# Moving normalisation, bias and residual work off VectorE in a fused audio-tower kernel

**Trace summary.** One profiled execution on the slowest core, in us unless ns is written; L12 is line 12 of the kernel. 1 busy time (PEld: TensorE's weight loads), 2 busy tenths in 40 slices (PEclk: granted clock), 3 DMA queues, 4 the chain that ended last, 5 costly groups with the idle time before them and its releaser, 6 DMA issues.

```text
span 1468.7 us, 25444 instructions
## 1 busy us (share of the span) xinstructions
PE 1097.2 (75%) x7659; PEld 898.3 (61%) x7659; DVE 1034.7 (70%) x6127; ACT 615.1 (42%) x1517; POOL 706.2 (48%) x839
## 2 busy tenths in 40 slices
PE   3655677587667887888767878978877879889882
PEld 1333444464445766776656657766757779878782
DVE  2259967996898769977897699869787688743000
ACT  1122113241423445555443355545435457646451
POOL 1034024302456356135577763237477757566733
PEclk8556557685758898998797989998788989999987
DMA  4400000000003224322214432233135544666682
GB/s 120 143 0 12 1 1 1 11 2 1 1 12 118 73 73 117 112 88 73 80 53 134 121 96 69 95 116 109 37 91 165 168 143 147 213 194 214 198 277 81
DMA packets 96657, 137.94 MB, mean 94 GB/s; under 512 B 9285, under 2 KB 71176, under 8 KB 96520
## 3 DMA queue, kind: packets, MB, share of 16 engines
q0 software_dynamic: 30336, 100.85, 22.0%
q1 hardware_dynamic: 66184, 35.47, 8.5%
HBM read 112.76 MB, written 23.53 MB: 93 GB/s over the span
## 4 chain that ended last, share of the span: by engine, by line
DVE 38%; PE 25%; POOL 15%; issue 11%; DMA 6%; ACT 4%; SPq 1%; DVEq 0%; POOLq 0%; ACTq 0%
PE bank L572 22%; POOL xs_dram L1133 5%; PE bank L576 4%; DVE idx L1561 3%; POOL gbuf L1119 3%; DVE top L1554 3%; DVE idx L1582 2%; POOL wbuf L1143 2%; DVE sc L1568 2%; DVE hot L1644 2%; DVE hot L1651 2%; DVE otile L1791 2%; DMA xin<-in_x_dram 2%; DVE cand L1614 2%; DVE cand L1603 2%
## 5 line engine op out<-in xcount | busy, mean ns | idle before, releaser
L1339 ACT ACTIVATE hid<-bank,wbuf 128x128 f32<-128x128 f32 x672 | 191.8, 370 | 122.5 <-PE bank L572 121.7
L1143 POOL DMA_INDIRECT wbuf<-in_c_experts_dram,wrow x168 | 176.0, 1048 | 71.1 <-PE bank L572 36.2
L572 PE MATMUL bank<-wbuf,hid 128*128 128x128 f32 x1344 | 198.7, 295 | 15.1 <-ACT hid L1339 11.2
L572 PEld LDWEIGHTS bank<-wbuf,hid 128*128 128x128 f32 x1344 | 180.4, 207 | 34.3 <-ACT hid L1339 26.2
L572 PE MATMUL bank<-xTs,wbuf 128*128 128x128 f32 x1344 | 194.8, 292 | 6.8 <-DMA wbuf<-in_c_experts_dram,wrow 4.9
L572 PEld LDWEIGHTS bank<-xTs,wbuf 128*128 128x128 f32 x1344 | 180.4, 207 | 12.3 <-issue 7.1
L1119 POOL DMA_INDIRECT gbuf<-ys_dram,slot x96 | 95.7, 997 | 50.0 <-issue 40.4
L1133 POOL DMA_INDIRECT xs_dram<-xtok,slot x96 | 100.9, 1052 | 36.3 <-issue 27.7
L1791 DVE SCALAR_TENSOR_TENSOR otile<-gbuf,wk,otile 128x128 f32<-128x128 f32 (+1 forms) x96 | 30.0, 367 | 112.7 <-DMA gbuf<-ys_dram,slot 111.9
L1108 POOL TENSOR_TENSOR cw_<-cw_,zr 128x432 f32<-128x432 f32 (+1 forms) x24 | 30.6, 1276 | 148.0 <-DVE zr L1626 147.9
L576 PE MATMUL bank<-ident,qc 128*128 128x128 f32 (+1 forms) x96 | 21.8, 370 | 86.0 <-DVE qc L1546 86.0
(11 more groups left out here) (256 smaller groups left out, 2740.9 us busy)
## 6 DMA issues: line engine op xcount, KB each, us to landing
xbuf<-xs_dram SPq DMA_DIRECT2D x39, 256.0 KB, 4.1
ys_dram<-ybuf SPq DMA_DIRECT2D x39, 256.0 KB, 3.6
xs_dram<-gbuf SPq DMA_DIRECT2D x2, 2432.0 KB, 15.9
xin<-in_x_dram SPq DMA_DIRECT2D x8, 372.0 KB
wbuf<-in_c_experts_dram,wrow POOLq DMA_INDIRECT x168, 4.8
xs_dram<-xtok,slot POOLq DMA_INDIRECT x96
gbuf<-ys_dram,slot POOLq DMA_INDIRECT x96
w<-in_L_ffn_se_w_dram SPq DMA_DIRECT2D x2, 512.0 KB
```

Of the source, the lines that this page charges most:

```text
L572: return pe.matmul(o, lhsT, rhs, start=start, stop=stop)
L1143: pool.indirect_dma_start(wbuf[:, r % RING, :], None, a["c_experts"], bass.IndirectOffsetOnAxis(wrow[:, bl % 2, t:t + 1], 0)).then_inc(w_i ...
L1339: ins = ae.activation(hid[:, k % 3, f, 0:n], UP[k % 2][:, 128 * f:128 * f + n], ACT.Gelu, bias=bias)
```

**Timings so far.**

| | before |
|---|---|
| median of 3 runs | 1475.68 us (1472.39 to 1482.78) |
| the profiled execution | 1470.79 us, its span 1468.7 us |
| busy PE (matmul) | 1097.2 us, 75% |
| busy PE (weight load) | 898.3 us, 61% |
| busy VectorE | 1034.7 us, 70% |
| busy ScalarE | 615.1 us, 42% |
| busy GpSimd | 706.2 us, 48% |

**Reference program.**

```python
h = tok(x, W, b)                          # 32 sequences, 92 tokens, 128 features
h = h + attn0(layernorm(h), ...)          # two highway layers, attention, two gates
h = h + peer(layernorm(h), ...)           # product-key experts
h = h + attn1(layernorm(h), ...)          # q/k/v with positions and biases
h = h + moe(layernorm(h), ...)            # 16 routed experts (4 per token), 2 shared

def layernorm(x):
    m, v = mean(x), var(x)
    return (x - m) / sqrt(v + 1e-5)

def peer(x, ...):
    q = (x @ Wq.T + bq).reshape(b, s, 8, 64)
    q = (q - mean(q)) / sqrt(var(q) + 1e-5) * ln_g + ln_b
    s0 = l2norm(q[..., :32]) @ l2norm(keys0).T      # 64 keys each
    s1 = l2norm(q[..., 32:]) @ l2norm(keys1).T
    sc0, ix0 = top_k(s0, 16); sc1, ix1 = top_k(s1, 16)
    fs, pos = top_k(all sums sc0 + sc1, 16)
    fi = (all sums ix0 + ix1)[pos]
    act = gelu(x . expert_down[fi])
    return sum(act * softmax(fs) * expert_up[fi])

def attn0(x, ...):
    ...
    z, r = sigmoid(concat @ ffW + ffb), sigmoid(concat @ frW + frb)
    return r * x + z * z
```

**Change tried.** Token normalisation moves to ScalarE as one activation with a scale and a bias, for which GpSimd computes a shift (-mean x rstd). The query bias becomes a matmul of one row of ones with the bias row, accumulated into the query product; the squares, and the query scaling on VectorE, then read PSUM. The residual sums and the positions are accumulated by matmuls with an identity (scaled by 1024 for the experts' sum), and ScalarE copies the sum out. `topn` moves to GpSimd, the index cast and the squares of the gate to ScalarE. `top`, `idx` and `idf` get two buffers, the semaphore increments `own_wait` go, and every table of ticks has new numbers.

```diff
--- before.py
+++ after.py
 
 S = 496
-X_IN = 1
-SETUP_PE = 276
-SETUP_ACT = 305
-SETUP_DVE = 275
-HALVE = 785
-SHARED_AT = 94
-ROUTED_AT = 208
-S_PACE = 10
-R_PACE = [21, 21, 12, 14, 11]
-GELU_LAG = 4
-DOWN_LAG = 18
-EVAC_LAG = 2
-TURN_LEAD = 13
-X_LEAD = 25
-W_LEAD = 81
-SCATTER_START = 41
+X_IN = 10
+SETUP_PE = 147
+SETUP_ACT = 185
+SETUP_DVE = 303
+HALVE = 709
+SHARED_AT = 91
+ROUTED_AT = 210
+S_PACE = 13
+R_PACE = [21, 21, 12, 14, 9]
+GELU_LAG = 10
+DOWN_LAG = 24
+EVAC_LAG = 7
+TURN_LEAD = 14
+X_LEAD = 22
+W_LEAD = 28
+SCATTER_START = 109
 SCATTER_PACE = 1
-FETCH_LAG = 16
-FETCH_PACE = 11
-ADD_LAG = 1
+FETCH_LAG = 44
+FETCH_PACE = 10
+ADD_LAG = 10
...
 DVE_AT = dict(
-    stats_a0=1, norm_a0=42, gated0=87, gated1=210, shift_a=219, sum_a=220, combine=264, stats_a1=271, norm_a1=313,
-    query_bias0=322, query_sum0=326, query_scale0=329, first_keys0=363, query_bias1=365, query_sum1=377,
-    first_indices0=378, query_scale1=379, drop_keys0=382, next_keys0=387, next_indices0=392, found0=406,
-    first_keys1=411, query_bias2=412, first_indices1=422, query_sum2=427, drop_keys1=431, query_scale2=437,
-    next_keys1=438, next_indices1=440, found1=444, first_pairs0=452, next_pairs0=474, weigh0=491, first_pairs1=518,
-    first_keys2=568, hot0=582, first_indices2=585, next_pairs1=603, weigh1=604, own_blocks0=646, drop_keys2=703,
-    hot1=708, next_keys2=708, next_indices2=716, found2=718, own_blocks1=721, first_pairs2=723, next_pairs2=743,
-    weigh2=746, hot2=811, own_blocks2=839, add_experts=846, stats_b0=849, norm_b0=855, add_positions=870,
-    shift_b=882, sum_b=886, add_attended=899, stats_b1=906, norm_b1=925, shift_logits=961, gate_probs=981,
-    picks=983, tile_counts=990, places=995, gates=1059, weight_rows=1075, pair_weights=1146)
+    stats_a0=6, gated0=119, gated1=207, shift_a=218, sum_a=228, combine=275, stats_a1=282, query_sum0=311,
+    query_scale0=340, first_keys0=364, query_sum1=368, first_indices0=384, query_scale1=384, drop_keys0=400,
+    next_keys0=409, next_indices0=415, first_keys1=446, query_sum2=456, first_indices1=463, query_scale2=470,
+    drop_keys1=474, next_keys1=478, first_pairs0=480, next_indices1=488, next_pairs0=490, weigh0=498,
+    first_pairs1=594, hot0=602, next_pairs1=629, weigh1=675, own_blocks0=682, first_keys2=684, first_indices2=697,
+    drop_keys2=704, hot1=710, next_keys2=718, next_indices2=726, own_blocks1=735, first_pairs2=744, next_pairs2=753,
+    weigh2=758, hot2=782, own_blocks2=828, stats_b0=838, shift_b=917, sum_b=947, stats_b1=972, shift_logits=995,
+    gate_probs=1006, picks=1007, tile_counts=1036, gates=1037, places=1063, weight_rows=1102, pair_weights=1328)
...
-        top = sb("top", [128, 2 * H, K])
+        top = sb("top", [128, 2, 2 * H, K])
         topn = sb("topn", [128, 2 * H, K])
-        idx = sb("idx", [128, 2 * H, K], U16)
-        idf = sb("idf", [128, 2 * H, K])
+        idx = sb("idx", [128, 2, 2 * H, K], U16)
...
+            def back_at_positions(g):
+                pe.wait_ge(h_ready[B], 2 * g + 1)
+                mm(B2[:, 0:N].rearrange("p (b l) -> p b l", l=L), ident[:, :],
+                   posT[:, :].unsqueeze(1).broadcast_to([128, GB, L]), stop=False)
+                pe.wait_ge(ln_xn[B], 2 * g + 1)
+                for s, (o, n) in enumerate(SUBS):
+                    ins = mm(B2[:, o:o + n], xn[B][0:n, s, :], ident[0:n, 0:n], start=False, stop=(s == NSUB - 1))
+                ins.then_inc(ln_b[B], 1)
+
             def gated(g, i, part):
...
+                if st == B:
+                    mm(B2[:, 0:N], ident[:, :], hT[:, :], stop=False)
                 for b in range(GB):
-                    ins = mm((B1, B2)[st][:, L * b:L * b + L], vtok[st][:, b, :], probT[st][:, L * b:L * b + L])
+                    ins = mm((B1, B2)[st][:, L * b:L * b + L], vtok[st][:, b, :], probT[st][:, L * b:L * b + L],
+                             start=(st == A), stop=(st == A or b == GB - 1))
                 ins.then_inc(att_mm[st], 1)
 
             def gate(g, i):
...
-                    pe.wait_ge(gate_act, 2 * g + 1)
+                    pe.wait_ge(gate_act, 3 * g + 1)
...
                 after(pe, ks_out, 3 * k)
-                mm(B0[0:n, :], hnT[:, o:o + n], wqcT[:, :]).then_inc(q_mm, 1)
+                mm(B0[0:n, :], hnT[:, o:o + n], wqcT[:, :], stop=False)
+                mm(B0[0:n, :], ones[0:1, 0:n], bqc[0:1, :], start=False).then_inc(q_mm, 1)
 
...
                 for q in range(Q8):
-                    ins = mm(B2[:, 0:N], upR[:, q, :], act[:, q, :], start=(q == 0), stop=(q == Q8 - 1))
-                ins.then_inc(up_mm, 1)
+                    mm(B2[:, 0:N], upR[:, q, :], act[:, q, :], start=(q == 0), stop=False)
+                mm(B2[:, 0:N], identW[:, :], hAT[:, g % 2, :], start=False).then_inc(up_mm, 1)
 
...
-                own_wait()
                 link(pool.tensor_scalar(rstd[st][:, :], mv[st][:, :, 1], EPS, None, ALU.add))
-                pool.tensor_tensor(rstd[st][:, :], rstd[st][:, :], nhalf[:, 0:NSUB], ALU.pow).then_inc(ln_rstd[st], 1)
+                pool.tensor_scalar(shift[st][:, :], mv[st][:, :, 0], -1.0, None, ALU.mult)
+                link(pool.tensor_tensor(rstd[st][:, :], rstd[st][:, :], nhalf[:, 0:NSUB], ALU.pow))
+                pool.tensor_tensor(shift[st][:, :], shift[st][:, :], rstd[st][:, :], ALU.mult).then_inc(ln_rstd[st], 1)
 
...
-                for src, dst in ((topn, cand[0:n, k % 2]), (idf, cexpert[0:n, k % 2])):
-                    v = src[0:n, :, :].rearrange("p (h t) k -> p h t k", t=2)
+                pool.wait_ge(n_inv, k + 1)
+                link(pool.tensor_tensor(topn[0:n], top[0:n, k % 2], spread(inv[:, k % 2, :], n, 2 * H, K), ALU.mult))
+                topn_n = topn[0:n]
+                for src, dst in ((topn_n, cand[0:n, k % 2]), (idf[0:n, k % 2], cexpert[0:n, k % 2])):
+                    if src is not topn_n:
+                        pool.wait_ge(idf_done, k + 1)
+                    v = src.rearrange("p (h t) k -> p h t k", t=2)
                     o = 0
                     for r, m, w in CELLS:
...
+            ae.mul(identW[:, :], ident[:, :], WSCALE)
...
+            def norm_tokens(st, g, i):
+                if st == B and i == 1 and g > 1:
+                    ae.wait_ge(xs_out, 16 * XDMAS * (BLOCKS[BLOCK_OF[g - 2]][-1] + 1))
+                ae.wait_ge(ln_rstd[st], 2 * g + i + 1)
+                x = xtok[:, g % 2, :, :] if st == B and i == 1 else xn[st]
+                for s, (o, n) in enumerate(SUBS):
+                    ins = ae.activation(x[0:n, s, :], LN_IN[st][0:n, 128 * s:128 * s + 128], ACT.Identity,
+                                        bias=shift[st][0:n, s:s + 1], scale=rstd[st][0:n, s:s + 1])
+                ins.then_inc(ln_xn[st], 1)
+
...
-                if st == B and g > 0:
+                if st == B and i == 1 and g > 0:
...
                 tanh_half((tT, cT)[i][:, :], B1[:, 0:N], ("ffb", "frb")[i]).then_inc(gate_act, 1)
+                if i == 0:
+                    ae.wait_ge(gate_act, 3 * g + 1)
+                    ae.activation(x2T[:, :], tT[:, :], ACT.Square, bias=nhalf[:, 0:1], scale=-0.5).then_inc(gate_act, 1)
+
+            def score_inputs(g):
+                ae.wait_ge(hw_x, 2 * g + 2)
+                ae.activation(uT[:, :], x2T[:, :], ACT.Identity, bias=col("aw", 1), scale=col("aw", 2)).then_inc(u_ready, 1)
 
...
                 n = SUBS[s][1]
-                ae.wait_ge(q_biased, 3 * g + s + 1)
-                ae.activation(sq[0:n, :], qc[0:n, :], ACT.Square).then_inc(q_sq, 1)
+                ae.wait_ge(q_mm, 3 * g + s + 1)
+                ae.activation(sq[0:n, :], B0[0:n, :], ACT.Square).then_inc(q_sq, 1)
...
+            def key_indices(g, s):
+                n, k = SUBS[s][1], 3 * g + s
+                ae.wait_ge(top_done, k + 1)
+                after(ae, cand_done, 2 * k - 2)
+                ae.copy(idf[0:n, k % 2], idx[0:n, k % 2]).then_inc(idf_done, 1)
+
 
...
+
+            def add_experts(g):
+                ae.wait_ge(up_mm, g + 1)
+                if g > 0:
+                    ae.wait_ge(ff_dn, S_END[g - 1])
+                ae.activation(hT[:, :], B2[:, 0:N], ACT.Identity, scale=1.0 / WSCALE).then_inc(h_ready[B], 1)
+
+            def add_attended(g):
+                ae.wait_ge(att_mm[B], g + 1)
+                ae.activation(hT[:, :], B2[:, 0:N], ACT.Identity, bias=col("bv")).then_inc(h_ready[B], 1)
 
...
-            dve.tensor_copy(merge16[:, :, :], merge[:, :, :])
+            dve.tensor_scalar(merge16[:, :, :], merge[:, :, :], 1.0 / WSCALE, None, ALU.mult)
...
-            def own_wait():
-
-                dve.sem_inc(v_met, 1)
...
-            def norm_tokens(st, g, i):
-                b = LN_IN[st]
-                if st == B and i == 1 and g > 1:
-                    dve.wait_ge(xs_out, 16 * XDMAS * (BLOCKS[BLOCK_OF[g - 2]][-1] + 1))
-                dve.wait_ge(ln_rstd[st], 2 * g + i + 1)
-                x = xtok[:, g % 2, :, :] if st == B and i == 1 else xn[st]
```

(131 more changed lines are left out.)

36 lines of the change are left out of this document (6 added, 30 removed).

**After the run.** Change in run time: -5.9%.

The change made the kernel faster: 1384.99 us (median of 4 runs, 1378.82 to 1396.31) against 1474.04 us for the kernel before in the same sessions, a ratio of 0.9414 with a 95% interval of 0.9357 to 0.947. That is 89 us less. The profiled execution has a span of 1376.8 us, against 1468.7 us.

The account below looks back on a forecast made before the run. The prediction took VectorE as the fullest engine of a pipeline, 83% full, with PE next. Of up to 130 us taken from VectorE it counted about half, 65 us less, giving 1412 us, range 1360 to 1466.

Parts of the forecast that it names:

- the likeliest case: Whole kernel: 1412 us, from counting 65 us less; faster by over 1% was given 0.82.
- What the change takes from VectorE: VectorE: some 95 us of moved operations plus 35 us on the query scaling, together up to 130 us of 1035.
- How much of it becomes time: Whole kernel: VectorE 83% full and PE next, so only about half of the 130 us counts, 65 us less.
- What PE gets: PE: 24 bias products and some 24 products of 368 columns at 574 ns, an estimated 30 us added.
- What ScalarE and GpSimd get: ScalarE gets some 45 us, which it has room for; GpSimd 24 products of 256 elements, an estimated 18 us.
- the way to the other side: New order, longer chains: VectorE's freed time becomes waits, PE bears 30 us more, end near 1495 us; slower by over 1%: 0.08.
- Start and tail: Before 110 us and the routed tail after 1300 us: they hold little of the moved work.

**Why the prediction was right.**

The prediction was 1412 us in a range of 1360 to 1466, faster by over 1% with 0.82. Measured were 1385.0 us, 89 us less than before, in the range and on the side that was forecast, and 27 us below the likeliest case. The work that leaves VectorE was sized rightly; what the new order does wasn't in the sum, and without it the sum would have had the wrong sign.

**Main cause.** PE's matmul queue waits far less for VectorE and GpSimd: 157 us of waits for VectorE became 58, and 73 us for GpSimd became 22. The first goes with the 127 us of work (of 1035) that VectorE lost, the second with the new order of the engines' steps, and both are needed. With the old work in the new order the kernel took 1454.2 us, with all moves in the old order 1508.1 us, slower than the 1474.0 us before, with both 1385.0 us. Taking only the token normalisations back to VectorE cost 39 us in the new order and saved 41 us in the old one. Which of the many changed places in the order matter was tested for the index cast and the normalisations alone; for the rest it stays open.

**What the change takes from VectorE** was put at 130 us: 95 us of moved operations and 35 us by which the query scaling (VectorE's multiply of the query by its inverse deviation) would shrink once it reads PSUM. The trace after shows 127.1 us less, and the scaling at 688 ns a piece in place of 2139. This step held within 3 us; its large terms had measured durations.

**How much of it becomes time** was put at half, 65 us. It was 89 us, or 0.7 of VectorE's 127 us. No row stood behind the half, and one share for all of VectorE's work doesn't exist. 96 added reductions that nobody waits for (65 us) cost 27 us in the changed kernel, about 0.4 of their length. The normalisations, for which PE waits, cost 39 us for 30 us of work. In the kernel before, letting the scaling alone read its query from PSUM took 32 us of busy time away right ahead of PE's transposes and gave 30 us. In the old order the moves together gave less than nothing, +36 us. That half came out near the measured time is in part luck.

**What PE gets** was put at an estimated 30 us, and here a row was misread. The 574 ns for 368 columns are the mean of one matmul instruction, and each of these products stands in the trace as two: 128 instructions for 64 products, 62.2 us, 0.97 us a product. Counted by product, the 24 products of 368 columns come to 23 us and the 24 bias products of 512 columns, at the same rate, to an estimated 32. The trace after shows 22.0 us (7.7, 6.3 and 8.0) and 31.6 us, so 54 us in place of 30. PE's whole busy time still rose by only 10 us, since the rest of its work was busy 1063 us in place of 1097; in the old order, with the same products, it rose by 49 us. So the miss in size hardly shows in the changed kernel's time. The clock may have a share in this: the mean granted clock was 0.838 of full speed after and 0.82 before, both between its two levels of 1.2 and 2.4 GHz; what share wasn't measured.

**What ScalarE and GpSimd get** was put at 45 and 18 us; they got 60 and 13. On GpSimd the 24 products of inverse norms took 14.9 us, and the two steps for the shift, which had stood in the prediction as a longer chain but not as work, 14.7; the largest multiply of expert weights shrank by 4 us and the issuing of transfers by 14 us.

**The new order** stood in the prediction only as the way to the other side, longer chains that turn the freed time into waits, with an end near 1495 us. That mechanism exists, but it belongs to the old order: with all moves there PE's waits for VectorE fell from 157 to 35 us, its waits for ScalarE rose from 76 to 179 us, and PE was busy 49 us longer, ending at 1508 us. ScalarE works in a fixed order like the others, and where the index cast stood too early, it idled 95.5 us ahead of it. With that cast back on VectorE the time was 1480.0 us, with the normalisations back as well 1439.1 us. So the sign of the moves hangs on the order: +36 us in the old one, -69 us in the new one. The page of the kernel before could show how much work would move, but not whether the new tables had room for it, and the prediction took the tables as neutral.

The Trainium skill says on the page "Perfetto Trace Analysis", under "Optimizing Scalar/DVE Operations", that where VectorE is saturated, offloading some work to ScalarE may make sense. VectorE was busy for 70% of the span here, and for 125 of 150 us in a full stretch, so it was near saturation at most. The runs agree in the new order and show a limit in the old one: the same offloading of the normalisations changed the time by -39 us and by +41 us.

**Start and tail** were expected to hold little. That held: the start didn't change, what follows the first query scaling of the last group fell by 9 us, and 83 us came from the seven periods between the first group and the last.

**What to carry to other kernels.**

In a pipeline of engines that each work in a fixed order, price a move by who waits for it and not by a common share of the busy time, and look at the receiving engine's order as hard as at the giving one's. A moved step must be issued when its input is there; a cast of 0.4 us that is issued 10 us too early stops all that stands behind it on its engine. Judge a move and an order together: each of these was small or harmful alone.

**What the runs showed of the hardware that was not expected.**

A VectorE multiply with both operands in SBUF can stand still until a GpSimd multiply that it meets has ended. In the kernel before, in order of time (start, duration):

```profile
681.05 3.30 POOL L1067 TENSOR_TENSOR act<-act,blockmask 128x1472 f32<-128x1472 f32 x1
...
682.09 2.81 DVE L1546 TENSOR_TENSOR qc<-qc,qr 128x512 f32<-128x512 f32 x1
```

The scaling ends at 684.90 us, 0.55 us after GpSimd's multiply. All 16 of its stretched pieces met that multiply, and the 8 others, which didn't meet it, took 0.69 us. In one of the 16 the multiply's recorded start is the later one (1201.74 us against 1201.17), and still VectorE ended 0.56 us after it; GpSimd's spans are rough. With one operand in PSUM the two overlap and nothing is stretched. In the kernel before with that one operand changed, 15 scalings ran inside the multiply, each in 0.69 us; in the changed kernel 2 did, here one of them:

```profile
364.50 3.30 POOL L1083 TENSOR_TENSOR act<-act,blockmask 128x1472 f32<-128x1472 f32 x1 [0.79 <-ACT act L1292]
...
364.85 0.69 DVE L1587 TENSOR_TENSOR qc<-bank,qr 128x512 f32<-128x512 f32 x1
```

The Trainium skill says on the page "SBUF — State Buffer", under "SBUF: two separate sides", that a VectorE operation with two SBUF inputs and a GpSimd operation that reads SBUF share a pair of ports, and that the later one is fully blocked. The rows above agree with it. Two runs show a limit of it: in the changed kernel with the scaling reading SBUF, and in the one with the old work in the new order, three scalings each began inside a GpSimd power of 128x16 elements, which also reads SBUF, and none was stretched. Why isn't shown. One of them, from the first of these runs:

```profile
114.25 2.93 POOL L1100 TENSOR_TENSOR inv<-inv,nhalf 128x16 f32<-128x16 f32 x1
...
114.96 0.69 DVE L1587 TENSOR_TENSOR qc<-sq,qr 112x512 f32<-112x512 f32 x1
```

The matmul of a single row is not cheap. The bias product of 1 row and 512 columns takes 31.6 us for 24 of them in the trace after, 1.3 us each, as much as the query product of 128 rows that it is added to:

```profile
L573 PE MATMUL bank<-wqcT,hnT 128*128 128x512 f32 (+1 forms) x48 | 31.4, 741 | 4.6 <-ACT hnT L1248 2.5 <-ACT sc L1321 2.0
```

Each of these products stands there as two instructions of 741 ns on average, so the x48 are 24 products; whoever prices a product from such a row has to halve the count.

Left open: PE was busy 1146.1 us with all moves in the old order and 1107.1 us in the new one, on the same 7779 matmul instructions, at a mean granted clock of 0.82 and 0.838. How much of the 39 us is the clock and how much is how closely the products follow each other wasn't taken apart.
